# Attention units rearranged: the division at the front of the next unit, the shift at a unit's end

## The edit

Three loops are put in another order; the instructions stay the same. TensorE turns the first half of a unit's scores, then projects, turns the previous unit's division, turns the second half, and then makes the previous unit's output. VectorE inverts and divides unit k-1 at the front of round k, takes the maximum of unit k+1 behind that, and shifts unit k+1 at the end of the round. ScalarE takes the two exponentials with the copy of the turned unit between them, and makes six of eight key copies in an odd unit and two in the next even one, where before it made three ahead of the exponentials and five behind, all in the odd unit.

```diff
             for k in range(UNITS):
+                turn_scores(k, 0)
+                if k % 2 and (k + 5) // 2 < BATCHES:
+                    project((k + 5) // 2)
                 if k >= 1:
                     turn_attn(k - 1)
-                if k % 2 and (k + 5) // 2 < BATCHES:
-                    project((k + 5) // 2)
+                turn_scores(k, 1)
+                if k >= 1:
+                    output(k - 1)
                 if k % 2 == 0 and k // 2 + 1 < BATCHES:
                     make_v(k // 2 + 1)
-                if k >= 1:
-                    output(k - 1)
...
-                turn_scores(k, 0)
-                turn_scores(k, 1)
...
             maximum(0)
+            shift(0)
...
             for k in range(UNITS):
...
+                if k >= 1:
+                    invert(k - 1)
+                if g0 is not None:
+                    add_places(g0)
+                if k >= 1:
+                    divide(k - 1)
+                if k + 1 < UNITS:
+                    maximum(k + 1)
                 if g0 is not None:
                     pick_places(g0)
-                shift(k)
                 if g2 is not None:
                     scale_score(g2)
+                if k % 2 == 0 and (k + 4) // 2 < BATCHES:
+                    swap_halves((k + 4) // 2)
+                if k % 2 and (k + 5) // 2 < BATCHES:
+                    rotate_sin((k + 5) // 2)
                 if g0 is not None:
                     sum_places(g0)
-                if k % 2 == 0 and (k + 4) // 2 < BATCHES:
-                    swap_halves((k + 4) // 2)
-                if k % 2 and k + 1 < UNITS:
-                    maximum(k + 1)
+                if g2 is not None:
+                    add_score(g2)
                 if k >= 1:
                     add_residual(k - 1)
                 if g2 is not None:
-                    add_score(g2)
+                    top_score(g2)
                 if k >= 1:
                     deviation_parts(k - 1)
                 if g2 is not None:
-                    top_score(g2)
+                    find_top(g2)
+                if k % 2 and (k + 5) // 2 < BATCHES:
+                    rotate_cos((k + 5) // 2)
                 if k >= UNITS - 2:
                     copy_rows(k - (UNITS - 2), k % 2)
-                if k % 2 == 0:
-                    maximum(k + 1)
                 if k == 4 * FULL_GROUPS + 7:
                     full_tiles()
-                if k % 2 and (k + 5) // 2 < BATCHES:
-                    rotate_sin((k + 5) // 2)
                 if k >= 1:
                     deviation(k - 1)
-                if k % 2 and (k + 5) // 2 < BATCHES:
-                    rotate_cos((k + 5) // 2)
...
                 if k >= 1:
                     add_eps(k - 1)
...
-                invert(k)
...
-                divide(k)
+                if k + 1 < UNITS:
+                    shift(k + 1)
...
             for k in range(UNITS):
+                exponentials(k, 0)
                 if k >= 1:
                     copy_turned(k - 1)
-                if k % 2 and (k + 3) // 2 < BATCHES:
-                    spread_k((k + 3) // 2, 0, 3)
+                exponentials(k, 1)
+                if k % 2 == 0 and k >= 2 and k // 2 + 1 < BATCHES:
+                    spread_k(k // 2 + 1, 6, HALF)
+                if k % 2 == 0 and k // 2 + 1 < BATCHES:
+                    copy_v(k // 2 + 1)
                 if k >= 8 and k % 4 == 0:
                     positions((k - 8) // 4)
+                if k % 2 and (k + 3) // 2 < BATCHES:
+                    spread_k((k + 3) // 2, 0, 6)
...
-                exponentials(k, 0)
-                exponentials(k, 1)
-                if k % 2 == 0 and k // 2 + 1 < BATCHES:
-                    copy_v(k // 2 + 1)
-                if k % 2 and (k + 3) // 2 < BATCHES:
-                    spread_k((k + 3) // 2, 3, HALF)
```

More of the change, by code:

```diff
@@ L853, in _ @@
                 g2 = (k - 6) // 4 if k >= 6 and k % 4 == 2 else None
-                g3 = (k - 7) // 4 if k >= 7 and k % 4 == 3 else None
                 g0 = (k - 8) // 4 if k >= 8 and k % 4 == 0 else None
+                if k >= 1:
[6 more added lines that the diff above has]
+                    maximum(k + 1)
                 if g0 is not None:
                     pick_places(g0)
-                shift(k)
                 if g2 is not None:
                     scale_score(g2)
+                if k % 2 == 0 and (k + 4) // 2 < BATCHES:
+                    swap_halves((k + 4) // 2)
+                if k % 2 and (k + 5) // 2 < BATCHES:
+                    rotate_sin((k + 5) // 2)
                 if g0 is not None:
                     sum_places(g0)
-                if k % 2 == 0 and (k + 4) // 2 < BATCHES:
-                    swap_halves((k + 4) // 2)
-                if k % 2 and k + 1 < UNITS:
-                    maximum(k + 1)
+                if g2 is not None:
+                    add_score(g2)
                 if k >= 1:
@@ L873, in _ @@
                 if g2 is not None:
-                    top_score(g2)
+                    find_top(g2)
+                if k % 2 and (k + 5) // 2 < BATCHES:
+                    rotate_cos((k + 5) // 2)
                 if k >= UNITS - 2:
                     copy_rows(k - (UNITS - 2), k % 2)
-                if k % 2 == 0:
-                    maximum(k + 1)
                 if k == 4 * FULL_GROUPS + 7:
                     full_tiles()
-                if k % 2 and (k + 5) // 2 < BATCHES:
-                    rotate_sin((k + 5) // 2)
                 if k >= 1:
                     deviation(k - 1)
-                if k % 2 and (k + 5) // 2 < BATCHES:
-                    rotate_cos((k + 5) // 2)
                 if g2 is not None:
-                    find_top(g2)
+                    key_experts(g2)
+                    top_key(g2)
                 if k >= 1:
@@ L891, in _ @@
                 if g2 is not None:
-                    key_experts(g2)
-                if g2 is not None:
-                    top_key(g2)
-                invert(k)
-                if g2 is not None:
-                    one_hot(g2)
-                if g3 is not None:
-                    add_places(g3)
-                divide(k)
+                    one_hot(g2)
+                if k + 1 < UNITS:
+                    shift(k + 1)
+            invert(UNITS - 1)
+            add_places(GROUPS - 2)
+            divide(UNITS - 1)
             pick_places(GROUPS - 2)
```

## The program it belongs to

```python
q = _split_heads(x @ Wq, h)
kv = _split_heads(x @ Wkv, h)
q = q * cos + _rotate_half(q) * sin
kv = kv * cos + _rotate_half(kv) * sin
...
lsim = jnp.einsum('csmd,csnd->csmn', qs_ccs, kvs_ccs)
...
attn1 = jax.nn.softmax(lsim, axis=-1)
...
out1 = jnp.einsum('csij,csjd->csid', attn1, kvs_ccs).reshape(-1, (s - 1) * m, d)
...
x = _layernorm(x + _L0_attn_ref(x, L0_attn_Wq, L0_attn_Wkv, L0_attn_Wo, L0_attn_bo, L0_attn_Wo0, L0_attn_bo0), axis=-1)
x = _layernorm(x + _L0_ffn_ref(x, L0_ffn_wr, L0_ffn_br, L0_ffn_w1, L0_ffn_b1, L0_ffn_w2, L0_ffn_b2), axis=-1)
```

## Where the time went without the edit

| quantity | value |
|---|---|
| time, median of 3 runs | 483.89 us (483.22 to 485.6) |
| profiled execution, its own time | 484.77 us |
| its span | 482.5 us |
| TensorE (PE) busy over the span | 441.0 us (91%) |
| VectorE (DVE) busy | 408.6 us (85%) |
| GpSimd (POOL) busy | 336.3 us (70%) |
| ScalarE (ACT) busy | 284.1 us (59%) |

### Profiler output for the unedited kernel

One profiled execution on the slowest core, in us unless ns is written; L12 is line 12 of the kernel. 1 busy time (PEld: TensorE's weight loads), 2 busy tenths in 40 slices (PEclk: granted clock), 3 DMA queues, 4 the chain that ended last, 5 costly groups with the idle time before them and its releaser, 6 DMA issues.

```text
span 482.5 us, 21953 instructions
## 1 busy us (share of the span) xinstructions
PE 441.0 (91%) x7770; PEld 328.5 (68%) x7771; DVE 408.6 (85%) x1426; ACT 284.1 (59%) x823; POOL 336.3 (70%) x460
## 2 busy tenths in 40 slices
PE   3899999999999999999999999778999999999980
PEld 2456656565656566566666565458999999999980
DVE  5499999999999999999999999785778877777771
ACT  3567666765676666667666666426555565556640
POOL 2444577678877877887877788455778877676773
PEclk9999999999999999999999999799999999999996
DMA  6734233533343334334434433257889998888810
GB/s 201 191 65 103 66 85 76 122 74 91 79 108 90 85 91 108 87 83 97 100 85 90 108 78 74 49 136 239 248 219 262 260 265 238 233 239 239 232 40 0
DMA packets 85470, 64.36 MB, mean 133 GB/s; under 512 B 41506, under 2 KB 73060, under 8 KB 85376
## 3 DMA queue, kind: packets, MB, share of 16 engines
q1 hardware_dynamic: 68736, 28.45, 25.3%
q10 hardware_dynamic: 12288, 26.05, 19.8%
q0 software_dynamic: 4352, 8.60, 5.0%
HBM read 49.18 MB, written 14.34 MB: 132 GB/s over the span
## 4 chain that ended last, share of the span: by engine, by line
PE 61%; ACT 13%; DVE 9%; issue 6%; DMA 5%; ACTq 2%; SPq 1%; POOL 1%; POOLq 0%; DVEq 0%
PE T L485 13%; PE S L475 12%; ACT k_own L951 8%; PE T L400 8%; PE M L414 5%; PE S L390 5%; PE M L358 5%; ACT prob_t L942 3%; PE M L449 2%; PE M L448 2%; PE S L378 2%; PE M L445 2%; DVE neg_max L575 2%; PE M L422 2%; DMA k_rows<-v_own 2%
## 5 line engine op out<-in xcount | busy, mean ns | idle before, releaser
L976 ACT ACTIVATE hidT<-S,w_tile 128x128 f32<-128x128 f32 x284 | 81.2, 368 | 56.0 <-PE S L475 53.4
L951 ACT ACTIVATE k_own<-k_pad,cf_sb 128x256 f32<-128x256 f32 x256 | 108.7, 503 | 2.4 <-POOL k_pad L1061 2.4
L942 ACT ACTIVATE prob_t<-T 128x512 f32<-128x512 f32 x128 | 69.6, 595 | 51.9 <-PE T L400 51.8
L1121 POOL DMA_INDIRECT out<-done_rows,token_i x71 | 71.6, 1009 | 19.1 <-issue 15.6
L575 DVE TENSOR_REDUCE neg_max<-S 128x16 f32<-128x1024 f32 x64 | 77.6, 1212 | 3.0 <-PE S L390 3.0
L485 PE MATMUL T<-w_sb,hidT 128*128 x568 | 77.0, 278 | 2.2 <-ACT hidT L976 1.6
L1088 POOL DMA_INDIRECT routed_rows<-row,place_i x64 | 68.8, 1075 | 13.8 <-issue 11.3
L581 DVE TENSOR_TENSOR below_max<-S,neg_max 128x1024 f32<-128x1024 f32 x64 | 77.7, 1214 | 0.1
L475 PE MATMUL S<-rowsT,w_tile 128*128 128x128 f32 x568 | 75.8, 276 | 0.0
L1074 POOL TENSOR_TENSOR rstd<-veps,cf_sb 128x1 f32<-128x1 f32 x64 | 36.3, 568 | 55.3 <-DVE veps L615 55.0
L485 PEld LDWEIGHTS T<-w_sb,hidT 128*128 128x128 f32 x568 | 69.0, 192 | 4.1 <-issue 3.3
(11 more groups left out here) (120 smaller groups left out, 706.4 us busy)
## 6 DMA issues: line engine op xcount, KB each, us to landing
w_tile<-w_with_b ACTq DMA_DIRECT2D x71, 322.0 KB
v_own<-k_rows SPq DMA_DIRECT2D x128, 72.0 KB, 2.4
rows_in<-routed_rows SPq DMA_DIRECT2D x71, 66.0 KB
k_rows<-v_rows SPq DMA_DIRECT2D x32, 144.0 KB, 2.9
xT<-x_turned SPq DMA_DIRECT2D x32, 128.0 KB, 2.8
x_in<-in_x SPq DMA_DIRECT2D x32, 128.0 KB, 3.5
out<-done_rows,token_i POOLq DMA_INDIRECT x71, 4.1
routed_rows<-row,place_i POOLq DMA_INDIRECT x64, 2.9
```

Source lines behind the costliest of these rows:

```text
L942: act.activation(prob_t[:, u % 2, 4 * half:4 * half + 4].rearrange("p n q -> p (n q)"), T[:, half], ACT.Exp, scale=SCALE).then_inc(prob_re ...
L951: ins = act.activation(k_own[:, b % 2, h, SEG:], k_pad[:, b % 2, SEG:], ACT.Identity, scale=cfs("own8")[:, h:h + 1])
L976: ins = act.activation(hidT[:, j % 2, c * P:(c + 1) * P], S[:, j % 2, c * P:(c + 1) * P], ACT.Gelu, bias=w1_tile[:, j % W1_RING, FF + c:FF ...
L1121: nc.gpsimd.indirect_dma_start(out=out_rows, out_offset=bass.IndirectOffsetOnAxis(ap=token_i[:, j:j + 1], axis=0), in_=done_rows[:, j], in ...
```

## Expected

The prediction took VectorE as the bound of the attention stage, busy 233.90 of 240.00 us. Its terms, 0.6 + 0.05 + 0.24 = 0.9 us in two units, 32 times, gave 28 us on 484: 512 us, range 494 to 528.

## On the chip

New time over old: 1.0658, so slower.

The changed kernel takes 516.51 us (515.33 to 518.48), against 484.08 us before in the same comparison: a ratio of 1.0658, 95% interval 1.0627 to 1.069, so 32.4 us slower.

What follows compares the result with a forecast made beforehand.

Steps and rivals of the forecast that it cites:

- That it gets slower: Whole kernel: VectorE can gain at most 6.1 us, new waits cost 28 us; slower given 0.85, same 0.07, faster 0.08.
- The wait of the residual addition in odd rounds: Attention loop, odd units: output ready about 3.0 us after the shift, VectorE's work lasts 2.4 us, so it waits about 0.6 us.
- even rounds: Attention loop, even units: the swap fills nearly the same place, no projection stands ahead; cost counted as 0.05 us.
- The dependent neighbours: VectorE, attention loop: about one more operation per unit needing its neighbour's result, 0.24 us in two units.
- the later value copies could only add: Attention loop: value copies come later in the unit, which can only add to the cost; no size given.

## Looking back

### Why the prediction was right in its time and wrong in a step

**The main cause.** VectorE bounds the attention loop, and the new order makes it 32.5 us longer for the same work: 17.1 us more idle and 15.4 us more busy. The idle time is the residual addition's, which waits for the output product 20.9 us in place of 1.4. Of the busy time, 8.0 us are three small operations of the expert choice that now run into GpSimd's additions, and 6.7 us are neighbouring operations that overlap less, as more of them need the result of the one before. With VectorE's new order alone, TensorE and ScalarE as before, the kernel already took 510.43 us, 24.9 us over the kernel before, and though the residual addition waits only 2.5 us there, VectorE is idle 7.8 us more than before and busy 16.8 us more. TensorE's and ScalarE's new order adds only the rest, about 6 us.

**That it gets slower: right.** The forecast argued that VectorE, busy 233.90 of 240.00 us in the middle of the loop, had at most 6.1 us to give, and that any new wait of it would show in the time. It forecast 512 us, 28 us more; measured were 516.51 us, 32.4 us more.

**The wait of the residual addition in odd rounds: its size right, its reason wrong in part.** The forecast had 0.6 us; the trace has 0.54 us, with the output ready for the addition 2.85 us after the shift's end (3.0 forecast) and VectorE's own work used up 2.30 us after it (2.4 forecast). But it summed the chain on TensorE as first half of the score turns, projection, turn, second half, output. The second half does not belong in that sum: between turn and output ScalarE copies the unit, 0.6 us in all, and the half ran beside that. Put behind the output, it gave nothing back (517.36 us). What does belong there is the copy itself. Before, the projection stood between the turn and the output and covered it; the new order puts the projection ahead of the turn. With the turn back ahead of the projection, and the half behind the output, the kernel took 507.36 us and the addition no longer waited in the middle of the loop. That is 9.2 us less, not the whole of the wait, as the sine product then waited for the projection, 4.8 us over the loop. The turn's move without the half's was not tried. The forecast's chain took the time from turn to residual addition, 1.97 us, from an order in which the copy was covered, and two errors, the half counted and the copy left out, nearly cancelled. That the size came out was luck. For even rounds the forecast had 0.05 us; from 50 to 290 us the trace shows the wait in odd rounds only.

**The dependent neighbours: right.** The forecast had 0.12 us for each operation that waits for its neighbour's result and one more of them in a unit, 0.24 us in two units, 7.7 us in all. With the addition of epsilon moved from right behind the variance, whose result it needs, to behind the next unit's shift, the kernel took 510.32 us, 6.2 us less. In the changed kernel's loop 190 operations of VectorE start 0.01 to 0.07 us behind their neighbour's end, 137 before: 53 more in 64 units. The loss of overlap is 6.7 us of busy time, and 1.4 us of the new idle time lies in gaps too short to be listed as waits: 8.1 us in all.

**The collision with GpSimd: not seen, a term put at nothing.** The forecast had no term for it. `at_top` and `keyed`, two small operations of the expert choice on VectorE, read both their inputs from SBUF. In the order before they came behind the row maximum and each took 192 ns in the median; now they come while GpSimd adds the halves of keys and queries, and take 346 and 650 ns. The Trainium skill, page "SBUF — State Buffer", section "Who interferes with whom", says that a VectorE instruction with two SBUF inputs contends with a GpSimd instruction that reads SBUF, as its second input comes through a read interface that the two share. The trace agrees for these additions: a blocked operation ended 0.04 to 0.07 us behind the addition's end. With the additions held back until the last operation of that group with two SBUF inputs, `chosen`, was done, the kernel took 506.17 us, 10.3 us less. With them held back only to `keyed`, `chosen` was blocked instead, 0.61 us, and the kernel still took 513.15 us.

**That the later value copies could only add: they added nothing.** In the changed kernel's trace from 50 to 290 us the product with the values waits for the residual addition alone, 16.3 us, and never for the values' transfer.

**How the sum came out near.** The forecast's 28 us were about 21 us of waits and 7.7 us of dependent neighbours. In the traces, the 32.5 us of the loop are, rounded, 15.7 us of listed waits (27.0 us against 11.3: the residual addition 19.5 us more, the reciprocal 5.3 us less, smaller ones 1.5 us more), 8.0 us of collision, 8.1 us of neighbours and 0.8 us of other operations that take longer. So the neighbours were right, the waits about 5 us too high, as the reciprocal's shorter wait was not counted, and the collision 8 us too low. That these two misses nearly cancel was luck too; the forecast was 4.5 us too low.

What taking a cost away gives back is another number, as these costs do not simply add: 9.2 us for the wait in odd rounds, 10.3 us for the collision, 14.7 us for both together, which left 501.78 us. That kernel is still 17.7 us above the kernel before. In its loop VectorE is busy 297.79 us, 7.8 us more than before, though the three operations of the expert choice are short again, and idle 23.0 us, 8.3 us more. Of this rest only the move of epsilon was tried, 6.2 us, and apart from these two edits.

### What to carry to other kernels

When an engine that is 95% busy or more is given a new order, count three things for it: the gap to each neighbour it depends on (0.12 us here), how long the chain through the other engines takes from its last result to its next input, with every hop and what covers it, and what runs on GpSimd while one of its operations reads two inputs from SBUF. A hop through a third engine, as ScalarE's copy here, costs nothing only as long as other work stands between its two ends (0.63 us here with nothing between). When a collision is moved and not removed, the next operation of the same kind takes it: look at that one's duration before judging the edit.

### What the runs showed of the hardware that was not expected

A 32-element operation of VectorE can take 0.65 us for 0.19 us when GpSimd's addition of 256 elements runs beside it; it ends with that addition, so it pays what is left of it, not a share. An operation with one input was not held: `top`, which takes each token's highest score, took 0.19 us (from 157.70) inside such an addition (157.61 to 158.33) in the changed kernel.

GpSimd's scaling of a row held an operation with two SBUF inputs for a part of its recorded time only. With epsilon behind the next unit's shift, the addition of the scores' bias, which reads two SBUF tensors, started 0.17 us into a scaling, took 0.32 us and ended at 114.53, 0.31 us ahead of the scaling's end:

```profile
114.04 0.80 POOL L1084 TENSOR_SCALAR row<-resid,mean_var,rstd 128x128 f32<-128x128 f32 x1
...
114.21 0.32 DVE L631 TENSOR_TENSOR score<-scaled,br_sb 128x32 f32<-128x32 f32 x1
```

In the kernel before, the same addition started 0.32 us into a scaling, took its usual 0.18 us and ended 0.31 us ahead of the scaling's end too:

```profile
106.50 0.81 POOL L1080 TENSOR_SCALAR row<-resid,mean_var,rstd 128x128 f32<-128x128 f32 x1
...
106.82 0.18 DVE L631 TENSOR_TENSOR score<-scaled,br_sb 128x32 f32<-128x32 f32 x1
```

Six more VectorE operations with two SBUF inputs, in the traces of two runs (the one with epsilon moved, and the one with the turn moved and the additions held back), started 0.19 to 0.25 us into a scaling; they took 0.24 to 0.30 us in place of 0.18 or 0.19 and ended 0.31 or 0.32 us ahead of its end. None that started 0.31 us into one or later took longer than usual. That fits a scaling that holds the other operation up to about 0.5 us of its recorded 0.8, an estimate from these rows; no run was made to test it, and spans on GpSimd are rough. The rule of the Trainium skill's page "SBUF — State Buffer", section "Who interferes with whom", that an operation with two SBUF inputs contends with a GpSimd instruction that reads SBUF, agrees with the first of the two: 0.32 us in place of 0.18.
